# Decoder scores as running sums over key blocks, and a separate order of work for each engine

**Profiler page.** The page is one execution under the profiler, slowest core; times in us unless marked ns, Lnnn a source line. Parts: engine busy times, 40 slices in busy tenths (PEclk is TensorE's granted clock), DMA queues, the critical chain, the costliest instruction groups (busy, mean ns, idle before and its releaser), DMA issues. The chain is left out here.

```text
span 3307.9 us, 53082 instructions
## 1 busy us (share of the span) xinstructions
PE 2987.9 (90%) x18216; PEld 1649.2 (50%) x18216; DVE 2235.6 (68%) x4574; ACT 1638.2 (50%) x2175; POOL 1589.4 (48%) x1618
## 2 busy tenths in 40 slices
PE   6776775999999899999999989999989999999998
PEld 3213212444445774444447754444458644444487
DVE  7436334787786566797785657978856578878654
ACT  3793792545554325555544335555543254555531
POOL 0000003767766127587663346777642276776611
PEclk9898896999999998999999999999999999999999
DMA  2000002001100112001000110010001200110011
GB/s 59 2 5 8 2 5 75 18 17 30 27 8 14 38 33 60 16 24 30 11 17 25 47 52 18 20 30 17 11 20 48 56 21 17 29 25 11 4 38 46
DMA packets 87080, 85.40 MB, mean 26 GB/s; under 512 B 17824, under 2 KB 64032, under 8 KB 86816
## 3 DMA queue, kind: packets, MB, share of 16 engines
q1 hardware_dynamic: 86816, 82.02, 9.6%
HBM read 36.35 MB, written 2.10 MB: 12 GB/s over the span
## 5 line engine op out<-in xcount | busy, mean ns | idle before, releaser
L1102 ACT ACTIVATE probs<-banks 128x1024 f32<-128x1024 f32 (+1 forms) x512 | 496.1, 969 | 464.2 <-PE banks L1203 393.2
L1022 POOL TENSOR_TENSOR prob_sum<-prob_sum,probs 128x512 f32<-128x512 f32 (+2 forms) x512 | 596.4, 1165 | 16.2 <-POOL prob_sum L1022 15.6
L888 DVE TENSOR_TENSOR prob_sum<-prob_sum,probs 128x512 f32<-128x512 f32 (+2 forms) x512 | 493.2, 963 | 124.8 <-PE banks L1223 49.1
L1223 PE MATMUL banks<-probs,values 128*64 128x512 f32 (+3 forms) x2560 | 497.4, 485 | 0.0
L528 DVE TENSOR_REDUCE earlier<-banks 128x1 f32<-128x512 f32 x512 | 328.5, 682 | 131.3 <-PE banks L730 131.1
L1029 POOL TENSOR_TENSOR mixed<-mixed,recip 128x512 f32<-128x512 f32 x128 | 178.5, 1394 | 390.7 <-ACT recip L626 385.4
L730 PE MATMUL banks<-k_hi,q_hi 64*128 64x512 f32 (+3 forms) x1536 | 288.3, 395 | 44.9 <-ACT q_hi L503 16.2
L530 DVE CUSTOM_DVE_ANT_0 unused<-banks,causal 128x128 f32<-128x128 f32 (+3 forms) x512 | 229.8, 485 | 140.9 <-PE banks L730 131.4
L1193 PE MATMUL banks<-q_hi,k_hi 64*128 64x512 f32 (+2 forms) x1536 | 293.3, 404 | 34.8 <-PEq L401 15.2
L487 POOL TENSOR_TENSOR swapped<-swapped,sin 128x512 f32<-128x512 f32 x160 | 223.7, 1398 | 207.0 <-DMA swapped<-raw 206.8
L932 DVE TENSOR_TENSOR probs<-banks,mixed 128x1024 f32<-128x1024 f32 x128 | 156.7, 1224 | 246.3 <-ACT mixed L1127 118.0
(11 more groups left out here) (186 smaller groups left out, 5029.6 us busy)
## 6 DMA issues: line engine op xcount, KB each, us to landing
swapped<-raw SPq DMA_DIRECT2D x640, 64.0 KB, 2.0
wgu<-in_wg_dram SPq DMA_DIRECT2D x64, 128.0 KB, 2.1
wgu<-in_wu_dram SPq DMA_DIRECT2D x64, 128.0 KB, 2.3
wd<-in_wd_dram SPq DMA_DIRECT2D x64, 128.0 KB, 2.3
shift<-maxrow SPq DMA_DIRECT2D x256, 2.0 KB
wq<-in_wq_pairs_dram SPq DMA_DIRECT2D x4, 512.0 KB, 3.6
wo<-in_wo_pairs_dram SPq DMA_DIRECT2D x4, 512.0 KB, 3.7
mixed<-in_x_dram SPq DMA_DIRECT2D x2, 512.0 KB, 5.1
```

The source lines that it names most:

```text
L888: dve.tensor_tensor(to, to, m.probs[s % PROBS][:, 0, column:column + HALF - q0], ALU.add).then_inc(m.s_add_v, 1)
L1022: pool.tensor_tensor(to, to, m.probs[s % PROBS][:, 1, column:column + HALF - q0], ALU.add).then_inc(m.s_add_p, 1)
L1102: act.activation(to[:, :, q0:HALF], scores[:, :].rearrange("p (k q) -> p k q", k=2)[:, :, q0:HALF], ACT.Exp, scale=1.0 / math.sqrt(HD)).th ...
L1223: mm = pe.matmul(heads[i * HD:(i + 1) * HD, q0:HALF], m.values[k_slot(kh)][:, (kt + x) % 4, g * HD:(g + 1) * HD], probs[:, i, column:colum ...
```

**Old kernel.**

- time, median of 3 runs: 3309.83 us (3306.83 to 3311.1)
- the profiled execution, its time: 3309.81 us
- the profiled execution, its span: 3307.9 us
- PE busy: 2987.9 us, 90%
- DVE busy: 2235.6 us, 68%
- ACT busy: 1638.2 us, 50%
- POOL busy: 1589.4 us, 48%
- granted TensorE clock, mean: 0.967

**Reference program.**

```python
def _attention(x, wq, wk, wv, wo, cos, sin, causal_bias):   # 16 heads of 64, 4 key/value heads
    q = (x @ wq).reshape(b, s, NH, HD).transpose(0, 2, 1, 3)
    k = (x @ wk).reshape(b, s, NKV, HD).transpose(0, 2, 1, 3)
    v = (x @ wv).reshape(b, s, NKV, HD).transpose(0, 2, 1, 3)
    q = q * c + _rot_half(q) * sn
    k = k * c + _rot_half(k) * sn
    scores = jnp.einsum('bhqd,bhkd->bhqk', q, repeat(k)) / sqrt(HD) + causal_bias
    out = jnp.einsum('bhqk,bhkd->bhqd', softmax(scores), repeat(v))
    return out.transpose(0, 2, 1, 3).reshape(b, s, NH * HD) @ wo
def _moe(x, wr, wg, wu, wd):                                 # 8 experts of 256, the best 2 weighted
    for e in range(E):
        out = out + comb[..., e:e + 1] * ((silu(x @ wg[e]) * (x @ wu[e])) @ wd[e])
for l in range(4):
    x = clip(x + _attention(_rms(x, ln1_w[l]), ...), -100, 100)
    x = clip(x + _moe(_rms(x, ln2_w[l]), ...), -100, 100)
```

**Modification.** A query's score against key block t is written as its score against block t-1 plus the product with the difference of the two blocks. The scores tile keeps its contents from step to step, each step adds three products with split differences (`d_hi`, `d_lo`), and the shift is put in once, at a pair's first step. The second block of a double step covers other columns of the tile, so it is seeded with the shift again and uses the keys themselves; it now covers 128 queries in place of 256, and the exponential of a double step covers 2 x 384 columns in place of 2 x 512. For each rotated key tile GpSimd forms the differences, ScalarE rounds them, and VectorE takes the rests. The coarse maximum writes its unused result to its PSUM bank. Every engine's program of a layer now follows a string of letters of its own. The ring of experts goes from four to two, with the third weight matrix loaded and waited for by itself.

```diff
-WRING = 4
+WRING = 2
 def products(s):
     q0 = first_query(s)
     if is_double(s):
-        return [(0, q0, 0), (1, q0 + P, q0 + P)]
+        return [(0, q0, q0), (1, q0 + P, q0 - P)]
...
-PLACES = (
-    "qk, ,q , qk, q,c c,c v,cvc d,cmc q,c ,mdc cc, qc, c,ccd ,mc c,q ,mc "
...
+TENSOR = (
+    "SqSkqSMqkqSMvMcScMvSccScmcqMdcSMMcScSdMmSccMScMcqSdMSmccSkMccSMdmMcScMcSqMqmcScdSccMScqMcSMdScMcMSmccMSdScMcMc"
...
@@ sines (GpSimd)
+    if plan.ropes[r][0] == "key":
...
+        pool.tensor_tensor(m.swapped[r % ROPES][:, P:HALF], rotated[:, P:HALF], rotated[:, 0:HALF - P], ALU.subtract).then_inc(m.s_diff, 1)
+        if kh % 2:
...
+            pool.tensor_tensor(m.swapped[r % ROPES][:, 0:P], rotated[:, 0:P], m.carry[:, gp, :], ALU.subtract).then_inc(m.s_diff, 1)
+        else:
+            pool.tensor_copy(m.swapped[r % ROPES][:, 0:P], rotated[:, 0:P]).then_inc(m.s_diff, 1)
@@ ScalarE
+def high_step(act, m, plan, r):
+    if plan.ropes[r][0] == "key":
...
+        act.copy(differences_of(m, plan.ropes[r])[0], m.swapped[r % ROPES][:, :]).then_inc(m.s_diff_high, 1)
@@ low (VectorE), for a key
+        dve.tensor_tensor(last_lo, m.rotated[r % ROPES][:, HALF - P:HALF], hi[:, HALF - P:HALF].bitcast(F32), ALU.subtract).then_inc(m.s_last_low, 1)
+        dve.wait_ge(m.s_diff_high, k + 1)
+        dve.tensor_tensor(step_lo, m.swapped[r % ROPES][:, :], step_hi.bitcast(F32), ALU.subtract).then_inc(m.s_low, 1)
@@ coarse (VectorE)
-                dve.tensor_tensor_reduce(out=m.unused[i][:, 0:keys], in0=bank[:, 0:keys], in1=m.causal[:, HALF - keys:HALF],
+                dve.tensor_tensor_reduce(out=bank[:, 0:keys], in0=bank[:, 0:keys], in1=m.causal[:, HALF - keys:HALF],
@@ layer_block, SyncE
+                if letter == "e":
+                    v = next(visit)
+                    if v >= WRING:
+                        sp.wait_ge(m.s_w_lo, v - WRING + 1)
+                    load_expert(sp, m, d, layer, v)
+                elif letter == "d":
+                    v = next(lower)
+                    if v >= WRING:
+                        sp.wait_ge(m.s_down_unit, FCH * (v - WRING + 1))
+                    load_down(sp, m, d, layer, v)
...
@@ score (TensorE)
-                for x, (stationary, moving) in enumerate(terms):
-                    for t, q0, column in blocks:
-                        for i in range(2):
...
-                for i in range(2):
...
-                    mm = pe.matmul(to, m.shift_one[rows, :], shift, start=False, stop=True, skip_group_check=True)
+                def seed(q0, column):
+                    for i, rows in enumerate(rows_of):
+                        pe.matmul(scores[:, i * HALF + column:i * HALF + column + HALF - q0], m.shift_one[rows, :], m.shift[h % SHIFTS][rows, q0:HALF],
+                                  start=True, stop=False, skip_group_check=True)
+                def add_products(terms, q0, column):
+                    for stationary, moving in terms:
+                        for i, rows in enumerate(rows_of):
+                            mm = pe.matmul(scores[:, i * HALF + column:i * HALF + column + HALF - q0], stationary[rows, :], moving[rows, q0:HALF],
+                                           start=False, stop=True, skip_group_check=True)
+                    return mm
+                keys = slice(t * P, (t + 1) * P)
+                step_hi, step_lo = m.d_hi[kh][:, gp, keys], m.d_lo[kh][:, gp, keys]
+                if kt == 0:
+                    seed(0, 0)
+                mm = add_products(((step_hi, q_hi), (step_hi, q_lo), (step_lo, q_hi)), first_query(s), first_query(s))
+                if is_double(s):
+                    q0, column = products(s)[1][1:3]
+                    k_hi, k_lo = m.k_hi[kh][:, gp, HALF - P:HALF], m.last_lo[kh][:, gp, :]
+                    seed(q0, column)
+                    mm = add_products(((k_hi, q_hi), (k_hi, q_lo), (k_lo, q_hi)), q0, column)
                 mm.then_inc(m.s_scores, 1)
@@ layer_block, TensorE (the other engines likewise, each by its own string)
-            for s in range(STEP_COUNT + MIX_LAG - 1):
-                if s < STEP_COUNT:
-                    score(s)
-                for n in units_at(s, 0):
-                    tensor_unit(pe, m, plan, n)
-                if s >= MIX_LAG:
-                    mix(s - MIX_LAG)
-                for n in units_at(s, 1):
-                    tensor_unit(pe, m, plan, n)
...
+            for letter in TENSOR:
+                if letter == "S":
+                    score(next(scored))
+                elif letter == "M":
+                    mix(next(mixed))
...
```

More of the change, by code:

```diff
@@ L14 @@
 from contextlib import ExitStack
+from itertools import islice
 import numpy as np
@@ L99, in first_query, with first_column @@
     return max(0, kt - 4 * PAIRS[h][1]) * P
+def first_column(s):
+    return min(column for _, _, column in products(s))
 def products(s):
@@ L132, in coarse_keys @@
     return (unit[2] + 1) * P if unit[3] else HALF
[L135 to L142, removed]
+NEXT_UNITS = (("norm", 2, 0), ("norm", 2, 1), ("key", 4, 0), ("query", 32), ("value", 4, 0), ("query", 33), ("value", 4, 1), ("query", 34),
+              *(("coarse", 32, qb, 1) for qb in range(4)), ("coarse", 33, 0, 1), ("maxima", 32),
+              *(("coarse", 33, qb, 1) for qb in range(1, 4)), ("maxima", 33), *(("coarse", 34, qb, 1) for qb in range(4)), ("maxima", 34))
 def next_units():
-    return [unit for slot in sorted(PE_NEXT) for unit in PE_NEXT[slot]]
+    return list(NEXT_UNITS)
 def late_units():
@@ new lines @@
+GPSIMD = (
+    "kksksksksakaskaskaokkasoakkaakoskkksokaakskkaaksoakkoaksaaokaokaaakasaaaakakkaoaaksaaaokakaasaokakakasaakoakka"
+    "asaasasokaakasakasaaokakakaaosakakakksakaaskskkkaasoksaakokaokakksakaskkoaokakskkkoaakakaokksaaaoskoskaakaaaak"
+    "kaakaoaaaakoakkasaaaakaoakskaaoaaakakakaaaskkkaaaaaowkakoaaakaaaakakkwaaoowwwwwwwwwwswswwsws"
+)
+SCALAR = (
+    "eqekeqheqkqheTvHvehmedhTqheeHhedeTmeqehdmeeTkehmdeTqemqeeHdehqThehedmTeeedTehedemeeqeeoTeeehdmeeeqeTeedeeemhee"
+    "TmqeeqRedeehenmneTheedeeekemqeTqehedHehqhveemekeeTevmdHeehehqeeTedeeqeemhkekeThevqmehdHeTeqmHehedqTehehomdeTqe"
+    "edmhTeveqehdmeTeehdemeqTedeemTehedqTeeqedemheRhoeeTetedetemeeTeeeemdeeqeTeqheedeemehxeTeedeeemeqeeTeeehdemeeeT"
+    "eedeemeeeTeedeeeTidiioiRititiiixiiiiiiiiiiRnkiniqvhqihvHqiiihmiiihmiiiim"
+)
@@ L207, in schedule, with units_by_letter @@
+def units_by_letter():
     elsewhere = set(late_units()) | {("key", 0, 0), *(("query", h) for h in range(3)), *(("value", 0, i) for i in range(2)),
                                      *(unit for h in range(3) for unit in coarse_units(h) + [("maxima", h)])}
[L209 to L213, removed]
@@ L214, in schedule @@
-    assert not any(left.values()) and len(at) == STEP_COUNT
-    return at
+    units = {letter: [] for letter in UNIT_LETTERS.values()}
+    for unit in [unit for _, _, unit in wanted() if unit not in elsewhere] + late_units() + next_units():
+        units[UNIT_LETTERS[unit[0]]].append(unit)
+    return units
 class Plan:
@@ L237, in rope_count, with key_number, keys_carried, rope_of_key @@
         return self.ropes.index(unit) + 1 if unit in self.ropes else 0
+    def key_number(self, r):
+        return sum(unit[0] == "key" for unit in self.ropes[:r])
+    def keys_carried(self, r):
+        return sum(unit[0] == "key" and unit[1] % 2 == 0 for unit in self.ropes[:r + 1])
+    def rope_of_key(self, k):
+        return [r for r, unit in enumerate(self.ropes) if unit[0] == "key"][k]
     def shifts_until(self, h):
@@ L302, in k_slot, with one_by_one @@
     return kh % (2 * BATCH) % K_RING
[L305 to L308, removed]
-FIRST_PLAN = Plan(next_units(), first_banks)
[L310 to L331, removed]
+UNITS_OF = units_by_letter()
+UNITS = [UNITS_OF[letter].pop(0) for letter in TENSOR if letter in UNITS_OF]
+UNITS_OF = units_by_letter()
+MAIN_UNITS = [unit for unit in UNITS if unit not in late_units() + next_units()]
+LAYER_PLAN = Plan(UNITS, layer_banks)
+LAST_PLAN = Plan([unit for unit in UNITS if unit not in next_units()], layer_banks)
+FIRST_PLAN = Plan(next_units(), first_banks)
+LAST_PROJECTION = max(n for n, unit in enumerate(UNITS) if unit in MAIN_UNITS and unit[0] in ("key", "query", "value"))
+def one_by_one(plan, kinds):
+    return {letter: iter([plan.place[unit] for unit in units if unit in plan.place and kinds(unit)]) for letter, units in UNITS_OF.items()}
 def key_half(h, kt):
@@ L415, in load_expert, with load_down, swap @@
     sp.dma_start(m.wgu[:, i, FF:2 * FF], d["wu"][layer, e]).then_inc(m.s_expert[i], 16)
[L416 to L419 removed]
+def load_down(sp, m, d, layer, v):
+    i, e = v % WRING, VISITS[v][1]
+    sp.dma_start(m.wd[:, i, :, :], d["wd"][layer, e].rearrange("(j p) c -> p j c", p=P)).then_inc(m.s_down_load[i], 16)
+def swap(sp, m, plan, r):
     sp.wait_ge(m.s_raw, r + 1)
     if r >= ROPES:
[L424 removed]
+        before = plan.ropes[r - ROPES]
```

(205 more changed lines are left out.)

191 lines of the change are left out of this document (67 added, 124 removed).

**Predicted.** The prediction took TensorE to bound the decoder. About 110 us less TensorE work and 45 us of idle time filled by the new orders, with nothing charged for differences, gave 3155 us, between 3085 and 3220.

**After the run.** The kernel now needs 1.2% more time.

The changed kernel takes 3345.26 us (median of 4 runs, 3342.55 to 3357.96) against 3308.33 us for the kernel before, a ratio of 1.0122 (95% interval 1.0106 to 1.0137). It was forecast at 3155 us; it is slower by 37 us.

The account below looks back on a forecast made before the run.

Parts of the forecast that it names:

- The new orders fill idle time: Whole decoder: new orders fill some of about 140 us of TensorE idle time; 45 us gained, possibly zero or double.
- Work taken from TensorE shortens the end nearly one for one: Attention: TensorE is the bound, so removing most shift matmuls saves 95 to 125 us, say 110.
- The narrow second block of a double step: Attention scores on TensorE: shrinking it from 256 to 128 columns in three pairs saves 0 to 23 us.
- The differences stay off the end: Helper engines: forming differences takes some 100 us on GpSimd over four layers, none at the end if keys are ready early.
- The strongest way to the other side: Orders and two-expert ring: TensorE waits 3 us more at 64 visits, 190 us, giving 3390 us; slower overall had chance 0.04.

**Why the prediction was wrong.**

The main cause of the loss is the new set of orders. With the old score arithmetic the new orders alone took 3395.55 us against 3306.87 us in the old ones, 89 us more; with the running sums 3345.26 against 3291.19 us, 54 us more. Both times the loss is waiting on TensorE and not work: its idle time over the whole span went from 316.5 to 395.9 us and from 372.8 to 432.6 us, while its busy time moved by 7 and 1 us. Against the forecast of 3155 us the time is 190 us too high, and three terms make that up: the orders (45 us of gain forecast, 54 us of loss measured), the matmuls (110 us forecast, 70 measured) and the differences (nothing forecast, 54 us measured) sum to 193 us; the forecast started from 3309.83 us, the runs from 3306.87, which is the 3 us between.

- **The new orders fill idle time, 45 us.** The step that failed, in sign. The prediction called it a guess that could be zero or double; a loss was outside of that. TensorE's idle time in the second layer's attention rose from 21 to 47 us. TensorE's new order, with the other engines following at fixed lags, took 3595.85 us, and the old TensorE order under the same rule 3355.16 us; with the other engines' own new orders it took 3345.26 us. The rule of fixed lags was made for the old order, and its lags alone cost 64 us over the old orders at their own, so 241 us is what TensorE's new order costs under that rule, not by any rule; which of the five orders would have to change is not shown. Scores with too little work between them were the obvious suspect, since a score right behind another waited 1.00 us for the exponential. Moving 64 of the 160 scores of a layer to even that out took 3385.97 us, worse than the change, but with TensorE's idle time as it was (434.9 against 432.6 us) and its busy time 39 us longer at a lower granted clock; so it neither convicts nor clears the short gaps. What one should move to make the new orders pay stays open.
- **Work taken from TensorE shortens the end nearly one for one.** Four fifths of it did, for the matmuls by themselves. The estimate was 95 to 125 us; by TensorE's busy time it was 85 to 89 us. The narrow second block of a double step, for which up to 23 us were allowed, saved next to nothing: pairs of 128 columns follow at 0.11 us, pairs of 256 at 0.11 to 0.12. Why it came out below 95 even so is not shown. With the matmuls changed, the exponentials of double steps narrower and no differences formed, 70 us reached the end (3237.21 us).
- **The differences stay off the end.** The second failed step. The prediction put some 100 us of them on GpSimd and none at the end, as long as keys are ready early. Forming them gave back 54 of those 70 us (3291.19 us in the old orders). Without GpSimd's part alone the kernel took 3249.24 us, so GpSimd's 54.5 us of subtractions and copies, with the waits of ScalarE and VectorE for them, cost 42 us. A busy share of about 75% was read as room, but the 1.7 us per key tile stand in GpSimd's program ahead of the next tile's rotation and of its sums: ScalarE's waits for rotated tiles grew from 175 to 214 us, the score products' wait for exponentials from 10.6 to 22.5 us and the wait for GpSimd's sums from 1.0 to 9.4 us. That chain, from rotation to rounding to the exponentials behind it, fits these waits; no run isolates it. The Trainium skill, "TensorE: Matmul & The Clock Gate", section "Architectural detail: the array is 16× 32×32, not 1× 128×128", states that the queues of VectorE and ScalarE are strictly first in, first out, and GpSimd's so for each of its Q7 processors; the 42 us agree with that, and no run here shows it by itself.
- **The strongest way to the other side** was that the new orders and the ring of two experts make TensorE wait 3 us more at each of 64 visits to an expert, 3390 us in all. It was right that orders could make TensorE wait, wrong on where. With ring and bank write alone the kernel took 3306.87 us, a ratio of 1.0000 to before, and the second layer's experts took 171.8 us before and 171.9 us after.

The mean granted clock over the whole span was 0.967 before and 0.962 after. It is not behind the orders' loss: in the profiled executions it was 0.967 in the old and 0.969 in the new orders with the old arithmetic, and 0.960 and 0.962 with the running sums. In the 54 us of the differences it may have a part (0.964 without them, 0.958 with them in the median of the runs), as in the runs with the scores moved apart (0.955) and with fixed lags (0.951 and 0.929); that part was not measured by itself.

**What to carry to other kernels.**

When work moves from the busiest engine to one that is 75% busy, price it at full length unless the rows show that nothing urgent stands behind it in that engine's list (here 42 us for 54.5 us of work). A new order of work is a change of its own, with a sign that busy shares do not tell: run it alone, with the old arithmetic, before the two are put together. In a schedule that is tuned across five engines, moving one kind of work by one step can cost more than the arithmetic saves: rotation, rounding and rest one step earlier cost 64 us here, and the sums in the old orders had saved 16. Read a slower run's busy and idle time before naming waits as the cause: with the scores moved apart the waits only changed places, and the matmuls took longer.

**What the runs showed of the hardware.**

- Pairs of matmuls on the two halves of the partitions were spaced 0.23 us at 512 columns, 0.11 to 0.12 us at 256 and 0.11 us at 128. In the 128-wide part of a double step the pairs' weight loads start 0.11 us apart as well (1743.42, 1743.53 and 1743.64 us). The Trainium skill, "TensorE: Matmul & The Clock Gate", section "Back-to-back issue gap", says that spacing is set by the weight load together with the matmul; the 0.11 us agree with that.
- When the coarse maximum's unused result went to PSUM and not to SBUF, the read of the accumulator behind it took 139 ns in place of 81 (1024 of them, 60 us more in sum). In the timeline the next operation starts together with the read, so most of that is hidden: VectorE's busy time rose by 16 us, from 2235.6 to 2251.4, and the end did not move (3306.87 against 3305.62 us). Before, then with ring and bank write alone:

```profile
L530 DVE DVE_READ_ACCUMULATOR2_ANT maxima<- 128x1 f32 x1024 | 82.9, 81 | 0.1
```

```profile
L562 DVE DVE_READ_ACCUMULATOR2_ANT maxima<- 128x1 f32 x1024 | 142.7, 139 | 0.0
```
